# A fused cross-attention and mixture-of-experts kernel: another order of the attention loop's work on TensorE, VectorE and ScalarE

## The chip, the cores and the metric

The kernel runs on one core of a Trainium2 chip. The metric is device time in microseconds of one launch, and the median of several launches is what kernels are compared by.

## What is computed

Two residual blocks over `x` of shape (8, 256, 256), that is 8 batches of 256 tokens with 256 features. The first is an mLSTM-like cross-attention with 8 heads of 32 features; the second is a soft mixture of 16 experts with 16 slots each.

```python
# attention, per batch and head; q = layernorm(x), k = v = ctx
itilde, ftilde = gates(q, k, v)                      # linear, (heads, seq)
csum   = cumsum(log_sigmoid(ftilde))
Dtilde = csum[i] - csum[j] + itilde[j]   for j <= i, else -inf
D      = exp(Dtilde - max_j Dtilde)                  # the decay matrix
C      = (q @ k.T) * D / sqrt(32)
H      = (C @ v) / (max(|sum_j C|, exp(-max_d)) + 1e-6)
x      = x + groupnorm_per_head(H) * gn_w + gn_b
# ffn: soft mixture of experts
xn     = layernorm(layernorm(x)); logits = unit(xn) @ unit(mu)
dispatch, combine = softmax over tokens, softmax over slots
x      = x + combine @ expert_mlp(dispatch.T @ xn)
```

## The kernel before, in words

Every engine runs a program written out by hand; semaphores join them, and nothing reorders an engine's own list. The order of the calls at the end of each engine's function is thus the order of its work.

**Three stages.** In the first (to about 38 us) inputs arrive, `x` is normalised and transposed, and the gate rows are made for the first four batches. The second is the attention loop, to about 176 us. The third is the mixture of experts, software-pipelined over batches, and the writing of the output.

**The attention loop.** It runs over v = 0..15, where v = 2b + c: batch b, and c is one of two chunks of 128 tokens. For each v:

- `args(v, half)` on TensorE, for 4 heads each: two bf16 products (L716, L718) put the exponents of the decay matrix in PSUM bank 4. ScalarE's `decay(v, half)` (L537) takes the exponential into `DEC`. As the bank is single, the next `args` waits for that `decay` (semaphore `dec_sb`).
- `scores(v)` (L752) puts q k-transposed of all 8 heads into banks 0 to 3. VectorE's `cmul(v)` (L1131) multiplies it with the decay. The next `scores` waits for this `cmul` (`c_sb`), since the banks are single too.
- `pv(b, c)` (L791, and L786 for c = 1) multiplies by the values into bank 6. For chunk 1 the contribution of all of chunk 0 enters as a state: `state(b)` computes, ahead of it, keys by values (L767) and a row factor (L772) in bank 7; VectorE's `kv(b)` (L1116) masks the first and `qf(b)` (L1123) multiplies the second into q. Both fill buffers that alternate with b.
- `transposed(b)` on ScalarE copies bank 6 and its square to SBUF (`HTS` L546, `SQT` L547); `recon(b, c)` on TensorE (L808, L811) turns them back, one batch later; `heads(b, c)` (L554) copies the result out.
- `post_a`, `post_b`, `lstats`, `lnorm` on VectorE, with `head_rs` (L447) and `lnrs` (L460) on GpSimd between them, form the head norm, the residual and the next layer norm, two and three batches behind.

`warm(n)` (L740) is a product whose result nobody reads: 128 by 512, into the bank that `recon` writes next. There is one ahead of each `recon`, so two a batch.

**Gate rows.** VectorE's `gate_rows_a/b` and `split_rows` make them for four batches at once (g = 0 and 1), with ScalarE's `softplus(g)` (L511 Exp, L513 Ln) between and `token_rows(g)` after. SyncE's queue then brings each batch's rows into `MROW` (3 transfers, L316) and `GROW` (2 transfers, L319), which `args` reads. `unit_mu()` (L1083, L1085) prepares a weight of the third stage.

**Order of the calls before.** TensorE, iteration v: scores(v+1), args(v+2, 0), recon(b-1, c), pv(b, c), args(v+2, 1), and for c = 0 state(b+1). VectorE, batch b: cmul(2b), post_a(b-2), kv(b+1), qf(b+1), lnorm(b-3), cmul(2b+1), post_b(b-2), lstats(b-2).

## Time and profile before

| what | value |
|---|---|
| median of 3 runs | 261.34 us (260.73 to 265.87) |
| the profiled execution | 260.07 us, its span 258.4 us |
| TensorE matmul busy | 213.3 us, 83% of the span |
| TensorE weight load busy | 143.8 us, 56% |
| VectorE busy | 144.4 us, 56% |
| ScalarE busy | 101.2 us, 39% |
| GpSimd busy | 82.9 us, 32% |
| granted TensorE clock, mean | 0.901 of full speed |
| chain that ended last | TensorE 69%, VectorE 13%, ScalarE 8%, issue 5% |

Busy shares are averages over stages with different limits. The span is what the trace covers; the profiled execution's own time is 1.67 us longer. A row of the timeline gives an instruction's start, its length, engine, source line and operation, what it writes and reads, and in brackets the idle time of its engine before it with what ended it. TensorE's records overlap by a little, so the price of a step is read from start to start.

### The profile page before, as it was taken

How to read it: one execution, taken by the hardware profiler on the slowest of the kernel's cores; microseconds unless marked ns; L12 is line 12 of the kernel's file. 1: busy time of each engine (PE TensorE's matmuls, PEld its weight loads, DVE VectorE, ACT ScalarE, POOL GpSimd, SP SyncE). 2: the span in 40 equal slices, each digit the busy share in tenths (PEclk: the TensorE clock that was granted, in tenths of full speed). 3: DMA queues.
4: the chain of work that ended last, by engine and by line, in shares of the span. 5: the costliest groups of instructions: out<-in, count | busy, mean ns of one | idle time of the engine just before them, and what ended most of it. 6: DMA issues, size and time to landing. Idle time of an engine off the chain costs nothing.

```text
span 258.4 us, 4203 instructions
## 1 busy us (share of the span) xinstructions
PE 213.3 (83%) x1515; PEld 143.8 (56%) x1515; DVE 144.4 (56%) x377; ACT 101.2 (39%) x242; POOL 82.9 (32%) x123
## 2 busy tenths in 40 slices
PE   0499999988696978695985959889769999779994
PEld 0366657434355535363553536557548988566663
DVE  2799994280854511915609146752998667225552
ACT  4184771319031142051160421445767876260000
POOL 5477886200041125261371531871550100000000
PEclk9999999999589557598696895999999999999999
DMA  5985930000100000000000000000000000001223
GB/s 161 313 253 109 210 64 4 9 1 21 28 3 3 4 4 0 3 2 2 3 4 0 0 3 0 0 4 0 1 0 3 0 0 4 0 3 41 84 82 122
DMA packets 14182, 9.96 MB, mean 39 GB/s; under 512 B 5561, under 2 KB 14145, under 8 KB 14161
## 3 DMA queue, kind: packets, MB, share of 16 engines
q1 hardware_dynamic: 14160, 9.69, 14.4%
q8 instruction: 12, 0.20, 0.3%
q14 instruction: 10, 0.07, 0.1%
HBM read 7.39 MB, written 2.10 MB: 37 GB/s over the span
## 4 chain that ended last, share of the span: by engine, by line
PE 69%; DVE 13%; ACT 8%; issue 5%; DMA 2%; SPq 2%; ACTq 0%; DVEq 0%
PE PS L740 10%; PE PS L971 6%; PE PS L682 5%; PE PS L881 4%; PE PS L752 4%; PE PS L718 4%; PE PS L716 4%; PE PS L791 4%; PE PS L808 4%; PE PS L834 3%; PE PS L959 3%; PE PS L786 3%; PE PS L811 2%; PE PS L772 2%; PE PS L767 2%
## 5 line engine op out<-in xcount | busy, mean ns | idle before, releaser
L447 POOL TENSOR_TENSOR SM<-SM,neghalf 128x16 f32<-128x16 f32 x8 | 23.8, 2971 | 36.9 <-DVE SM L1153 36.9
L740 PE MATMUL PS<-QKT,ident 128*128 128x512 f32 x40 | 29.1, 817 | 3.3 <-ACT SQT L547 3.2
L1116 DVE TENSOR_TENSOR KVS<-PS,blockmask 128x256 f32<-128x256 f32 x8 | 3.4, 424 | 50.2 <-PE PS L772 50.2
L752 PE MATMUL PS<-QKT 32*128 32x128 f32 x256 | 16.0, 363 | 16.0 <-DVE D L1131 8.4
L537 ACT ACTIVATE D<-PS 128x512 f32<-128x512 f32 x16 | 9.5, 596 | 33.6 <-PE PS L718 29.5
L752 PEld LDWEIGHTS PS<-QKT 32*128 32x128 f32 x256 | 12.2, 243 | 18.8 <-DVE D L1131 9.8
L537 ACT ACTIVATE C<-PS 128x512 f32<-128x512 f32 x16 | 9.5, 595 | 33.1 <-PE PS L718 33.1
L460 POOL TENSOR_TENSOR SS<-SS,neghalf 128x2 f32<-128x2 f32 x8 | 6.6, 829 | 43.6 <-DVE SS L1180 43.6
L808 PEld LDWEIGHTS PS<-RP,HTS 128*128 128x128 f32 x64 | 13.1, 253 | 11.5 <-issue 11.5
L554 ACT COPY HB<-PS 128x272 f32<-128x272 f32 x16 | 6.2, 386 | 28.3 <-PE PS L811 28.3
L682 PE MATMUL PS<-QKT,WZ 128*64 128x256 f32 x64 | 16.2, 401 | 0.0
L834 PE MATMUL PS<-MU,QKT 128*128 128x256 f32 x64 | 15.3, 381 | 0.6 <-ACT QKT L581 0.6
L971 PE MATMUL PS<-QKT,VE 128*128 128x256 f32 x64 | 15.7, 390 | 0.0
L716 PE MATMUL PS<-late,identb 128*128 128x512 bf16 x30 | 13.3, 444 | 2.8 <-ACT D L537 2.4
L493 ACT COPY QKT<-PS 128x512 f32<-128x512 f32 x16 | 8.8, 588 | 14.4 <-PE PS L672 14.4
L971 PEld LDWEIGHTS PS<-QKT,VE 128*128 128x128 f32 x64 | 11.6, 189 | 4.2 <-issue 2.5
L718 PE MATMUL PS<-MROW,GROW 15*128 15x512 bf16 x30 | 13.3, 443 | 0.0
L834 PEld LDWEIGHTS PS<-MU,QKT 128*128 128x128 f32 x64 | 11.8, 190 | 2.3 <-issue 0.8
L808 PE MATMUL PS<-RP,HTS 128*128 128x132 f32 x64 | 12.9, 338 | 0.0
L740 PEld LDWEIGHTS PS<-QKT,ident 128*128 128x128 f32 x40 | 7.4, 230 | 9.3 <-ACT SQT L547 4.8
L336 POOL TENSOR_TENSOR VE<-C,VM 128x248 f32<-128x248 f32 x16 | 10.8, 696 | 5.0 <-DVE VM L1010 5.0
L1300 DVE SCALAR_TENSOR_TENSOR QKT<-PS,RCI,Q 128x256 f32<-128x256 f32 x16 | 7.0, 479 | 9.3 <-PE PS L971 9.3
(183 smaller groups left out, 479.5 us busy)
## 6 DMA issues: line engine op xcount, KB each, us to landing
X<-in_x SPq DMA_DIRECT2D x8, 256.0 KB, 4.6
C<-in_ctx SPq DMA_DIRECT2D x16, 128.0 KB, 4.3
W<-in_L_ffn_w SPq DMA_DIRECT2D x4, 512.0 KB, 8.8
out<-QKT SPq DMA_DIRECT2D x8, 256.0 KB, 2.1
MROW<-MHL SPq DMA_DIRECT2D x24, 4.0 KB
MU<-in_L_ffn_mu SPq DMA_DIRECT2D x1, 256.0 KB, 4.3
GROW<-GHL SPq DMA_DIRECT2D x16, 6.0 KB
B2R<-in_L_ffn_b SPq DMA_DIRECT2D x16, 16.0 KB, 1.7
```

What stands on the lines that cost most here:

```text
L336: pool.tensor_tensor(VE[:, NC * b + c, :, 0:HD - 1], CX[c][:, b].rearrange("p (h v) -> p h v", h=H)[:, :, 0:HD - 1], VM[:, NC * b + c].uns ...
L447: pool.tensor_tensor(SM[:, u, 4], SM[:, u, 3], neghalf[:], ALU.pow).then_inc(gn_rs, 1)
L537: act.activation(DEC[b % 2][:, c, half:H:2, :], PS[:, 6 if v == 0 and half == 1 else 4, :].rearrange("p (h i) -> p h i", h=HPC), ACT.Exp). ...
L682: mm = pe.matmul(PS[0:2 * GH, 2 + g, 0:SEQ], WZ[:, k, w:w + 2 * GH], QKT[:, NC * b:NC * b + NC, k, :], start=(b % GB == 0 and k == 0), sto ...
L716: pe.matmul(PS[:, 4, :].rearrange("p (j i) -> p j i", j=HPC), identb[:], late[:].unsqueeze(1).to_broadcast([P, HPC, P]), start=True, stop= ...
L718: pe.matmul(PS[:, 4, :].rearrange("p (j i) -> p j i", j=HPC), GROW[r0:r0 + KR, half, c * P:(c + 1) * P], MROW[r0:r0 + KR, HPC * half:HPC * ...
L740: pe.matmul(PS[:, 5, :], ident[:], QKT[:, NT - 1].rearrange("p k n -> p (k n)"), start=True, stop=True)
L752: mm = pe.matmul(PS[:, r, hh * P:(hh + 1) * P], QKT[rows, v, DC + hh, :], QKT[rows, v, hh, :], start=True, stop=True)
L791: mm = pe.matmul(PS[HD * r:HD * r + HD, 6, (2 * c + hh) * P:(2 * c + hh + 1) * P], VE[:, NC * b + c, HPC * hh + r, :], DEC[b % 2][:, c, 2 ...
L808: pe.matmul(PS[:, 5, hh * HW:(hh + 1) * HW], HTS[:, c, hh, :], RP[:, hh].rearrange("p r x -> p (r x)"), start=True, stop=True)
L834: mm = pe.matmul(PS[:, 1, c * ES:(c + 1) * ES], XNT[:, b % 2, k, c * P:(c + 1) * P], MU[:, k], start=(k == 0), stop=(k == DC - 1))
L971: mm = pe.matmul(PS[:, 4 + b % 2, c * D:(c + 1) * D], ECT[:, b, k, c * P:(c + 1) * P], SO[:, b % 2, k], start=(k == 0), stop=(k == EC - 1))
```

## The change

The state and its row factor become two functions on TensorE: `state(b)` writes keys by values and signals `kv_ps`; `factor(b)` follows one iteration later and signals the new `f_ps`. On VectorE `kv(b+1)` moves behind `cmul(2b+1)`, and `qf(b)` comes after `cmul(2b)` of its own batch. On TensorE the order in an iteration is now args(v+2, 0), scores(v+1), pv(b, c), recon(b-1, c), args(v+2, 1), then state(b+1) for c = 0 or factor(b+1) for c = 1. `HTS` and `SQT` get two buffers, and `transposed(b)` runs ahead of `heads(b-1, 1)`. `recon` issues its unread product only for c = 0. `softplus(1)` moves from behind the loop's first `transposed` call to between the first four `decay` calls, `gate_rows_b(1)` and `split_rows(1)` and `token_rows(1)` come earlier, `unit_mu` later, `sqn` into the other chunk. The two `GROW` transfers of batch 0 go from SyncE's queue to ScalarE's. `LS` and `CS` share memory with `RES`.

TensorE before, from iteration 6 (b = 3, c = 0) on; L752 is scores, L716 and L718 args, L740 the unread product, L808 and L811 recon, L791 pv, L767 and L772 the state and its factor:

```order
125 L752 MATMUL PS<-QKT 128x128 x8
126 L716 MATMUL PS<-late,identb 128x512
127 L718 MATMUL PS<-MROW,GROW 128x512
128 L740 MATMUL PS<-QKT,ident 128x512
129 L808 MATMUL PS<-RP,HTS 128x132 x2
130 L811 MATMUL PS<-RS,SQT 128x4 x2
131 L791 MATMUL PS<-C,VE 32x128 x8
132 L716 MATMUL PS<-late,identb 128x512
133 L718 MATMUL PS<-MROW,GROW 128x512
134 L767 MATMUL PS<-VE,EK 128x128 x2
```

TensorE of the change, an iteration with c = 1 between two others; L720 and L722 are args, L756 scores, L794 and L799 pv, L817 and L820 recon, L780 the factor, L769 the state of the iteration before:

```order
109 L769 MATMUL PS<-VE,EK 128x128 x2
110 L720 MATMUL PS<-late,identb 128x512
111 L722 MATMUL PS<-MROW,GROW 128x512
112 L756 MATMUL PS<-QKT 128x128 x8
113 L794 MATMUL PS<-QF,KVS 128x128
114 L799 MATMUL PS<-D,VE 32x128 x4
115 L794 MATMUL PS<-QF,KVS 128x128
116 L799 MATMUL PS<-D,VE 32x128 x4
117 L817 MATMUL PS<-RP,HTS 128x132 x2
118 L820 MATMUL PS<-RS,SQT 128x4 x2
119 L720 MATMUL PS<-late,identb 128x512
120 L722 MATMUL PS<-MROW,GROW 128x512
```

The args of the chunk after next stand ahead of scores, recon stands behind pv and has no unread product here, and the factor no longer follows the state directly.

VectorE before, around the second cmul (L1131) of a batch; L1116 is kv, L1123 qf, L1197 lnorm, L1161 and L1167 post_b:

```order
143 L1144 SCALAR_TENSOR_TENSOR SM<-HB 128x16
144 L1147 SCALAR_TENSOR_TENSOR SM<-SM,TT 128x16
145 L1150 SCALAR_TENSOR_TENSOR SM<-SM 128x16
146 L1153 SCALAR_TENSOR_TENSOR SM<-HB,SM 128x16
147 L1116 TENSOR_TENSOR KVS<-PS,blockmask 128x256
148 L1123 TENSOR_TENSOR QF<-QKT,PS 128x256
149 L1197 SCALAR_TENSOR_TENSOR QKT<-QKT,SS,BET 128x256 x2
150 L1131 TENSOR_TENSOR D<-PS,D 128x1024
151 L1161 TENSOR_TENSOR NRM<-HB,SM 128x512
```

VectorE of the change at the same place; L1145 is cmul, L1137 qf, L1130 kv, L1211 lnorm, L1175 post_b:

```order
141 L1145 TENSOR_TENSOR D<-PS,D 128x1024
142 L1137 TENSOR_TENSOR QF<-QKT,PS 128x256
143 L1158 SCALAR_TENSOR_TENSOR SM<-HB 128x16
144 L1161 SCALAR_TENSOR_TENSOR SM<-SM,TT 128x16
145 L1164 SCALAR_TENSOR_TENSOR SM<-SM 128x16
146 L1167 SCALAR_TENSOR_TENSOR SM<-HB,SM 128x16
147 L1211 SCALAR_TENSOR_TENSOR QKT<-QKT,SS,BET 128x256 x2
148 L1145 TENSOR_TENSOR D<-PS,D 128x1024
149 L1130 TENSOR_TENSOR KVS<-PS,blockmask 128x256
150 L1175 TENSOR_TENSOR NRM<-HB,SM 128x512
```

The masking of the state (kv) has moved behind the second cmul.

ScalarE of the change where the loop begins; L537 is decay, L511 and L513 softplus:

```order
18 L611 DMA GROW<-GHL 12x1x256 x2
19 L537 ACTIVATE D<-PS 128x4x128 x2
20 L511 ACTIVATE JNK<-JNK 32x256
21 L513 ACT_TABLE_LOAD
22 L513 ACTIVATE JNK<-JNK,ones 32x256
23 L537 ACT_TABLE_LOAD
24 L537 ACTIVATE D<-PS 128x4x128 x2
25 L537 ACTIVATE C<-PS 128x4x128 x3
```

Before, eight decays stood in a row there, and softplus with its two table loads came behind the first HTS and SQT.

The diff, without the moves of declarations:

```diff
--- before.py
+++ after.py
@@ -140,8 +139,8 @@
         EK = sb("EK", [P, 2, H, HD])
         KVS = sb("KVS", [P, 2, 2, HPC * HD])
         QF = sb("QF", [P, 2, DC, P])
-        HTS = sb("HTS", [P, NC, 2, P])
-        SQT = sb("SQT", [P, NC, 2, P])
+        HTS = sb("HTS", [P, 2, NC, 2, P])
+        SQT = sb("SQT", [P, 2, NC, 2, P])
         HB = sb("HB", [P, 2, NC, 2 * HW + H])
         SM = sb("SM", [P, 2, 5, NC * H])
         NRM = sb("NRM", [P, 2, NC, D])
...
@@ -314,7 +314,7 @@
                 r0 = RB * (b % 2)
                 for a in range(NS):
                     sp.dma_start(MROW[r0 + a:r0 + a + 1], MHL[hb, b // GB, a, :]).then_inc(rows_in[b % 2], 16)
-                for k in range(2):
+                for k in range(2 if b else 0):
                     hk = slice(H * (b % GB) + HPC * k, H * (b % GB) + HPC * k + HPC)
                     sp.dma_start(GROW[r0 + NS:r0 + KR, k, :], GHL[hk, b // GB]).then_inc(rows_in[b % 2], 16)
                 if b == GB - 1:
@@ -541,10 +541,10 @@
             def transposed(b):
 
                 act.wait_ge(hd_ps, NC * b + NC)
-                if b >= 1:
-                    act.wait_ge(rec_ps, NC * b)
-                act.copy(HTS[:].rearrange("p c k i -> p (c k i)"), PS[:, 6, :]).then_inc(hts_sb, 1)
-                act.activation(SQT[:].rearrange("p c k i -> p (c k i)"), PS[:, 6, :], ACT.Square).then_inc(hts_sb, 1)
+                if b >= 2:
+                    act.wait_ge(rec_ps, NC * (b - 1))
+                act.copy(HTS[:, b % 2].rearrange("p c k i -> p (c k i)"), PS[:, 6, :]).then_inc(hts_sb, 1)
+                act.activation(SQT[:, b % 2].rearrange("p c k i -> p (c k i)"), PS[:, 6, :], ACT.Square).then_inc(hts_sb, 1)
 
             def heads(b, c):
 
@@ -605,25 +605,29 @@
                     act.copy(SIN[k][:, :, b, :], PS[:, 5, k * ES:(k + 1) * ES].rearrange("p (e s) -> p e s", e=E)).then_inc(slot_sb, 1)
 
 
-            for v in range(2):
-                decay(v, 0)
-                decay(v, 1)
+            act.wait_ge(rows_one, 1)
+            act.wait_ge(split, 2 * NS)
+            for k in range(2):
+                act.dma_start(GROW[NS:KR, k, :], GHL[HPC * k:HPC * k + HPC, 0]).then_inc(rows_in[0], 16)
+            decay(0, 0)
+            decay(0, 1)
+            softplus(1)
+            decay(1, 0)
+            decay(1, 1)
             for v in range(NT):
                 b, c = divmod(v, NC)
                 if v + 2 < NT:
                     decay(v + 2, 0)
+                if v == 3:
+                    token_rows(1)
+                if c == 1:
+                    transposed(b)
                 if b >= 1:
                     heads(b - 1, c)
                 if v + 2 < NT:
                     decay(v + 2, 1)
-                if v == 5:
-                    token_rows(1)
-                if c == 1:
-                    transposed(b)
-                    if v == 1:
-                        softplus(1)
-                    if b >= 3:
-                        sqn(b - 3)
+                if c == 0 and b >= 3:
+                    sqn(b - 3)
 
             for k in range(NB + 5):
                 if k <= 1:
@@ -760,19 +764,23 @@
                     pe.wait_ge(ve_ones, 1)
                     pe.wait_ge(rep_sb, 1)
                 if b >= 1:
-                    pe.wait_ge(kv_sb, b)
                     pe.wait_ge(qf_sb, b)
-                g, n = b // GB, H * (b % GB)
                 for hh in range(2):
-                    pe.matmul(PS[:, 7, (2 + hh) * P:(3 + hh) * P],
+                    mm = pe.matmul(PS[:, 7, (2 + hh) * P:(3 + hh) * P],
                               EK[:, b % 2, hh * HPC:(hh + 1) * HPC, :],
                               VE[:, NC * b, hh * HPC:(hh + 1) * HPC, :].rearrange("p h v -> p (h v)"),
                               start=True, stop=True)
+                mm.then_inc(kv_ps, 1)
+
+            def factor(b):
+                if b >= 1:
+                    pe.wait_ge(kv_sb, b + 1)
+                g, n = b // GB, H * (b % GB)
                 for hh in range(2):
                     mm = pe.matmul(PS[:, 7, hh * P:(hh + 1) * P],
                                    REP[:, n + HPC * hh:n + HPC * hh + HPC, :].rearrange("r h v -> r (h v)"),
                                    ROWS[:, g, 3, :], start=True, stop=True)
-                mm.then_inc(kv_ps, 1)
+                mm.then_inc(f_ps, 1)
 
             def pv(b, c):
                 pe.wait_ge(c_sb, NC * b + c + 1)
@@ -803,12 +811,13 @@
                     pe.wait_ge(rowsT_sb, 2)
                 if b == 2 and c == 0:
                     pe.wait_ge(rowsT_sb, 4)
-                warm(1)
+                if c == 0:
+                    warm(1)
                 for hh in range(2):
-                    pe.matmul(PS[:, 5, hh * HW:(hh + 1) * HW], HTS[:, c, hh, :],
+                    pe.matmul(PS[:, 5, hh * HW:(hh + 1) * HW], HTS[:, b % 2, c, hh, :],
                               RP[:, hh].rearrange("p r x -> p (r x)"), start=True, stop=True)
                 for hh in range(2):
-                    mm = pe.matmul(PS[:, 5, 2 * HW + HPC * hh:2 * HW + HPC * hh + HPC], SQT[:, c, hh, :], RS4[:],
+                    mm = pe.matmul(PS[:, 5, 2 * HW + HPC * hh:2 * HW + HPC * hh + HPC], SQT[:, b % 2, c, hh, :], RS4[:],
                                    start=True, stop=True)
                 mm.then_inc(rec_ps, 1)
 
@@ -896,6 +905,7 @@
             args_direct(1)
             scores(0)
             state(0)
+            factor(0)
             pe.wait_ge(rowsT_sb, 2)
             warm(1)
             args(1, 0)
@@ -903,17 +913,20 @@
             args(1, 1)
             for v in range(NT):
                 b, c = divmod(v, NC)
+                if v + 2 < NT:
+                    args(v + 2, 0)
                 if v + 1 < NT:
                     scores(v + 1)
-                if v + 2 < NT:
-                    args(v + 2, 0)
+                pv(b, c)
                 if b >= 1:
                     recon(b - 1, c)
-                pv(b, c)
                 if v + 2 < NT:
                     args(v + 2, 1)
-                if c == 0 and b + 1 < NB:
-                    state(b + 1)
+                if b + 1 < NB:
+                    if c == 0:
+                        state(b + 1)
+                    else:
+                        factor(b + 1)
                 if v < 2:
                     warm(1)
                 if v == 5:
...
@@ -1110,6 +1123,7 @@
             def kv(b):
                 dve.wait_ge(kv_ps, b + 1)
                 if b == 0:
+                    dve.wait_ge(f_ps, 1)
                     dve.wait_ge(const_step, 4)
                 if b >= 2:
                     dve.wait_ge(ho_ps, b - 1)
@@ -1117,7 +1131,7 @@
                                   blockmask[:].unsqueeze(1).to_broadcast([P, 2, HPC * HD]), ALU.mult).then_inc(kv_sb, 1)
 
             def qf(b):
-                dve.wait_ge(kv_ps, b + 1)
+                dve.wait_ge(f_ps, b + 1)
                 if b >= 2:
                     dve.wait_ge(ho_ps, b - 1)
                 dve.tensor_tensor(QF[:, b % 2], QKT[:, NC * b + 1, 0:DC, :],
@@ -1225,26 +1239,26 @@
                 dve.tensor_copy(ED[:, b % 2].rearrange("p c e -> p (c e)"), PS[:, 3, :]).then_inc(ed_sb, 1)
 
 
-            kv(0)
-            qf(0)
             for b in range(NB):
                 cmul(NC * b)
-                if b == 2:
-                    split_rows(1)
+                if b == 0:
+                    kv(0)
+                qf(b)
+                if b == 1:
+                    gate_rows_b(1)
                 if b == 3:
                     token_cols(1)
                 if b >= 2:
                     post_a(b - 2)
-                if b + 1 < NB:
-                    kv(b + 1)
-                    qf(b + 1)
                 if b >= 3:
                     lnorm(b - 3)
                 cmul(NC * b + 1)
-                if b == 0:
+                if b + 1 < NB:
+                    kv(b + 1)
+                if b == 1:
+                    split_rows(1)
+                if b == 2:
                     unit_mu()
-                if b == 1:
-                    gate_rows_b(1)
                 if b >= 2:
                     post_b(b - 2)
                     lstats(b - 2)
```

## Rows read from the trace of the kernel before

**Rows 1.** The page's part 2: granted TensorE clock in 40 slices of 6.46 us, tenths.

```profile
PEclk9999999999589557598696895999999999999999
```

**Rows 2.** All waits: who waited for whom, us in total, times, longest.

```profile
DVE KVS L1116 <- PE PS L772: 50.2, 8, 7.9
```

**Rows 3.** Timeline, batch 4, VectorE and the scores behind it: start us, us.

```profile
118.88 0.42 DVE L1116 TENSOR_TENSOR KVS<-PS,blockmask 128x256 f32<-128x256 f32 x1 [6.94 <-PE PS L772]
...
119.55 0.88 DVE L1197 SCALAR_TENSOR_TENSOR QKT<-QKT,SS,BET 128x256 f32<-128x256 f32 x2
...
120.34 1.22 DVE L1131 TENSOR_TENSOR D<-PS,D 128x1024 f32<-128x1024 f32 x1
...
121.48 0.68 DVE L1161 TENSOR_TENSOR NRM<-HB,SM 128x512 f32<-128x512 f32 x1
...
121.61 1.24 PE L752 MATMUL PS<-QKT 32*128 32x128 f32 x16 [2.77 <-DVE D L1131]
...
124.80 1.22 DVE L1131 TENSOR_TENSOR C<-PS,C 128x1024 f32<-128x1024 f32 x1
```

**Rows 4.** Timeline, TensorE, the rest of that batch at full clock.

```profile
127.19 0.47 PE L786 MATMUL PS<-QF,KVS 128*128 128x128 f32 x2
...
128.72 0.39 PE L716 MATMUL PS<-late,identb 128*128 128x512 bf16 x1
...
130.20 0.38 PE L716 MATMUL PS<-late,identb 128*128 128x512 bf16 x1 [0.33 <-ACT C L537]
...
131.09 1.12 PE L740 MATMUL PS<-QKT,ident 128*128 128x512 f32 x2 [0.19 <-ACT SQT L547]
...
132.05 0.61 PE L808 MATMUL PS<-RP,HTS 128*128 128x132 f32 x4
...
132.94 0.64 PE L791 MATMUL PS<-C,VE 128*32 128x128 f32 x16
...
133.51 0.39 PE L716 MATMUL PS<-late,identb 128*128 128x512 bf16 x1
...
134.15 0.71 PE L767 MATMUL PS<-VE,EK 128*128 128x128 f32 x4
...
134.79 0.71 PE L772 MATMUL PS<-ROWS,REP 32*128 32x128 f32 x4
...
138.27 1.24 PE L752 MATMUL PS<-QKT 32*128 32x128 f32 x16 [2.77 <-DVE C L1131]
```

**Rows 5.** Timeline, TensorE, an earlier scores at full clock.

```profile
53.89 0.73 PE L752 MATMUL PS<-QKT 32*128 32x128 f32 x16 [0.92 <-DVE D L1131]
```

**Rows 6.** Timeline, ScalarE: second decay; then softplus with its table load.

```profile
42.69 0.60 ACT L537 ACTIVATE D<-PS 128x512 f32<-128x512 f32 x1 [1.78 <-PE PS L734]
...
59.52 1.28 ACT L513 ACT_TABLE_LOAD   x1
...
60.81 0.51 ACT L513 ACTIVATE JNK<-JNK,ones 32x256 f32<-32x256 f32 x1
```

**Rows 7.** Timeline, SyncE's queue: the GROW transfers of batch 0.

```profile
42.31 1.38 SPq L319 DMA_DIRECT2D GROW<-GHL  x2
```

**Rows 8.** Timeline, VectorE: the two operations of unit_mu.

```profile
53.76 1.74 DVE L1083 RECIPROCAL MUN<-MUN 128x256 f32<-128x256 f32 x1
...
55.53 0.69 DVE L1085 TENSOR_TENSOR MU<-MU,MUN 128x512 f32<-128x512 f32 x1
```

**Rows 9.** Timeline, TensorE, from the last scores to the third stage.

```profile
162.84 0.83 PE L752 MATMUL PS<-QKT 32*128 32x128 f32 x16
...
164.89 1.12 PE L740 MATMUL PS<-QKT,ident 128*128 128x512 f32 x2 [1.22 <-ACT SQT L547]
...
171.92 1.13 PE L740 MATMUL PS<-QKT,ident 128*128 128x512 f32 x2 [1.20 <-ACT SQT L547]
...
176.62 1.68 PE L834 MATMUL PS<-MU,QKT 128*128 128x256 f32 x7
```

**Rows 10.** Timeline, GpSimd: head_rs in batch 4.

```profile
128.68 2.90 POOL L447 TENSOR_TENSOR SM<-SM,neghalf 128x16 f32<-128x16 f32 x1 [3.05 <-DVE SM L1153]
```

More of the change, by code:

```diff
@@ L94, in xattn_ffn @@
         GHL = sb("GHL", [GH, 2, NS, SEQ], BF16)
-        RES = sb("RES", [GH, 2, SEQ])
         IND = sb("IND", [P, 2, HPC])
@@ L131, in xattn_ffn @@
         FA = JNK[0:2 * GH]
-        LS = sb("LS", [GH, SEQ])
-        CS = sb("CS", [GH, SEQ])
+        RES = sb("RES", [GH, 2, SEQ])
+        LS, CS = RES[:, 0], RES[:, 1]
         G = sb("G", [P, 2, SEQ])
@@ L198, in xattn_ffn @@
         res_step = sem("res_step")
+        f_ps = sem("f_ps")
         qf_sb = sem("qf_sb")
@@ L1039, in gate_rows_b @@
                 dve.wait_ge(sig_l, g + 1)
-                dve.scalar_tensor_tensor(out=LS[:], in0=GT[GH:], scalar=0.0, in1=FA[GH:], op0=ALU.min,
+                dve.scalar_tensor_tensor(out=LS, in0=GT[GH:], scalar=0.0, in1=FA[GH:], op0=ALU.min,
                                          op1=ALU.subtract).then_inc(st, 1)
                 dve.wait_ge(st, n + 3)
-                dve.tensor_tensor_scan(CS[:], ones[0:GH, 0:1].to_broadcast([GH, SEQ]), LS[:], 0.0,
+                dve.tensor_tensor_scan(CS, ones[0:GH, 0:1].to_broadcast([GH, SEQ]), LS, 0.0,
                                        ALU.mult, ALU.add).then_inc(st, 1)
                 dve.wait_ge(st, n + 4)
-                dve.tensor_tensor(G[0:GH, g], GT[0:GH], CS[:], ALU.subtract).then_inc(st, 1)
+                dve.tensor_tensor(G[0:GH, g], GT[0:GH], CS, ALU.subtract).then_inc(st, 1)
                 dve.wait_ge(st, n + 5)
@@ L1054, in gate_rows_b @@
                     dve.wait_ge(tok_rows, 3)
-                dve.tensor_tensor(CM[:], CS[:], M[:, g], ALU.add).then_inc(st, 1)
+                dve.tensor_tensor(CM[:], CS, M[:, g], ALU.add).then_inc(st, 1)
             def split_rows(g):
```

## The prediction, made before the changed kernel was run

> **What bounds the kernel now.** I read the page first: TensorE is busiest, but its granted clock falls only in the middle of the run [rows 1], which is the attention loop. Before and after it the clock is full. So the loop is where time can be had, and the question is what TensorE waits for there. The list of waits names VectorE's kv as the operation that waits longest on TensorE's state products, eight times, 50.2 us in all [rows 2]. That idleness costs nothing by itself; what matters is what stands behind kv in VectorE's list. The timeline of batch 4 shows it [rows 3]. kv starts at 118.88, as soon as TensorE is done with the state and its factor, which are the last things in TensorE's iteration. Behind kv stand qf, lnorm (119.55) and only then the second cmul (120.34), for which the next scores wait. TensorE stands idle for 2.77 us, until 121.61. The same 2.77 us recur at 138.27 [rows 4]. The cmul needed neither kv nor lnorm; it is a closed circle of two lists in order.
>
> The idle stretch has a second price. The scores behind it take 1.24 us, while an earlier scores took 0.73 [rows 3, 5]. TensorE then runs at the lower of its two clocks (1.2 instead of 2.4 GHz) until pv begins at 127.19 [rows 4]. So 121.61 to 127.19, 5.58 us, holds scores, args, unread product and recon. I price these at full clock below: 0.73 + 0.64 + 0.96 + 0.89 = 3.22 us. The factor is 1.73, and 2.4 us are lost. A batch takes 16.66 us (121.61 to 138.27).
>
> **Prices at full clock, start to start.** From rows 4: unread product 0.96 (131.09 to 132.05); recon 0.89 (to 132.94); pv of chunk 0 0.57 (to 133.51); one args 0.64 (to 134.15); state 0.64 (to 134.79); factor 0.64, of the same form; pv of chunk 1 1.53 (127.19 to 128.72). Scores 0.73 [rows 5].
>
> **The circle goes.** After the change the second cmul stands ahead of kv, so scores no longer wait for the state. kv is needed only by pv of its chunk 1 and by the factor, which come most of an iteration later. What is late next is the single bank of args. TensorE had scores between two args of the same bank and still waited 0.33 us for the decay [rows 4]. Now a state or a factor of about the same length stands there, so I take 0.3 us in each iteration.
>
> An iteration with c = 0 is then two args 1.28, scores 0.73, pv 0.57, unread product 0.96, recon 0.89, state 0.64 and the gap 0.3, together 5.37. One with c = 1 has pv at 1.53 and no unread product, again 5.37. TensorE becomes the bound at 10.74 us a batch instead of 16.66. The unread product that goes is worth its full 0.96 now, since nothing else is late in its place. The gaps of 0.3 us are smaller than the 0.92 ahead of the full-clock scores [rows 5], so I expect the full clock. Recon without a product before it could show its first weight load: 0 to 0.2 us a batch; I take 0, the nearest row being recon behind the product, where no load shows.
>
> **Does VectorE keep up?** From kv on it has kv 0.34 (0.42 less the overlap), post_b and lstats 3.32 (121.48 to 124.80) and cmul 1.22 [rows 3], 4.9 us. Between the end of a state and the scores that need this cmul TensorE has gap, args, scores, pv, recon, args, factor, gap and args: 0.3 + 0.64 + 0.73 + 1.53 + 0.89 + 0.64 + 0.64 + 0.3 + 0.64 = 6.3 us. So 1.4 us are left. Once they are not: in batch 2 unit_mu stands there, 1.74 and 0.69 us [rows 8]. Then 7.3 us of VectorE stand against 6.3 and 0.3 for the transposes of the second row group. I charge 1.4 us for both.
>
> **The start.** SyncE's queue sheds two issues, 1.38 us [rows 7], and so starts batch 1's rows earlier; ScalarE takes them over. They delay only the first decay, which has until the second at 42.69. Here I charge nothing; were the cover gone it would be 1.4 us. Behind the second decay (ends 43.29) softplus now stands: Exp and Ln at 0.51 each and two loads at 1.28 [rows 6], 3.58 us. The third decay ends at 47.5. The next args take 0.32 to the second half of the pair, and 1.16 from there to the next args (that is the 0.33 wait with scores between), so the first iteration starts at 49.0. The loop no longer pays for them at 59.5. The gate rows of the second group move ahead with softplus: they now lie in VectorE's slack of batch 1, and their transposes come an iteration and a half after token_rows. The two squares of sqn only change the chunk, on an engine that is busy 39% of the span; both cost nothing here, and if that cover were gone, about what head_rs has to spare (below).
>
> In rows 6 Ln starts at 60.81, 0.01 us after the load ended, so this load carries nothing behind it. The Trainium skill, in "ScalarE: Activation LUTs", section "What ACT_TABLE_LOAD costs", gives about 1.28 us for the load and another 1.38 us of drain for every switch. By this rule the two switches would put the start 2.8 us later and the forecast at 224; the row speaks against it.
>
> **The sum.** Iteration 0 has no recon: 1.28 + 0.73 + 0.57 + 0.64 + 0.96 = 4.18, iteration 1: 1.28 + 0.73 + 1.53 + 0.64 + 0.96 = 5.14. Twelve at 5.37 make 64.4, and 1.4 for batch 2. 49.0 + 4.2 + 5.1 + 64.4 + 1.4 = 124.1 for the last scores, which stood at 162.84 [rows 9]: 38.7 us earlier. From there to the third stage (176.62) two of the unread products go, 1.9 us. The waits for SQT of 1.22 and 1.20 us go too [rows 9]. The first goes since two buffers let ScalarE run ahead. Of the second I keep 0.3. That makes 4.0 us. The third stage is unchanged, and its engines come to it with the same work left. So 42.7 us, and 260.07 - 42.7 = 217.4 for an execution like the profiled one. I add 2.4 for one fall of the clock, at the start (gaps of 0.4 and 0.8 us close together) or at the 1.1 us of unit_mu. The median before was 1.3 above the profiled execution. The forecast is 221 us.
>
> Bounds of this case: no fall of the clock and no gap ahead of args give 221 - 2.4 - 4.2 = 214, and 212 with the batch 2 term gone too. Three falls and 0.2 us more per batch give 227.
>
> **Rivals.** (A) The clock falls in every batch though the long gap is gone, because small gaps remain. For it: one gap of 2.77 us was enough for the low clock [rows 3, 4], and no row here says what many short ones do. Against it: 0.92 and 0.33 us were followed by full clock [rows 4, 5]. Price: seven more falls, 17 us: 238. The Trainium skill says, in "TensorE: Matmul & The Clock Gate", section "A second HAM failure mode: psum-queue depth-cycling", that frequent small idles between groups of matmuls can make the clock swing up and down. This kernel would be such a case by that rule. Chance 0.12.
>
> (B) VectorE and GpSimd become the bound. post_b waits for head_rs, 2.90 us on GpSimd [rows 10], behind post_a. post_a ends some 1.3 us into the even iteration and kv of its end comes at 5.4, so head_rs has 1.1 us to spare. If GpSimd's list is late by more than that and the 1.4 us of VectorE, each batch grows. For 2 us in seven batches: 235. Chance 0.08.
>
> (C) Slower than before: without two idle stretches but also with half the unread products, TensorE stays at the low clock through the loop. Its 84.9 us (49.0 to 133.9) at 1.73 become 146.9, and the third stage starts at 195.9 instead of 176.62: 281 with the median's 1.3. It decides from the point where 58 us of full-clock work are done at the low clock (58 x 0.73 = 42.7), about two thirds of the loop. In the rows here the low clock begins behind gaps of 2.77 us. Chance 0.03.
>
> (D) The change doesn't do what it says: pv still waits for a kv that is now later, and the same 2.8 us move from scores to pv. kv of the next batch is issued over 2 us before its pv, which speaks against it. Only the unread products and the softplus would be won: 8 + 2 us and 250; with half of it under 2%: chance 0.04, of which 0.02 within 2%.
>
> **How the numbers follow.** The main case has 0.73. The range from 212 to 235 holds it and (B), and leaves (A) and the slower ones out but for a part of (A) with fewer falls. A measurement of this kernel can tell 2%, about 5 us, from no change. Faster by more: 0.73 + 0.12 + 0.08 + 0.02 = 0.95; within: 0.02; slower: 0.03.
>
> **What would show it.** The granted clock in the middle of the run at 9 nearly throughout; the wait of scores for cmul gone except once near 80 us; start to start of the state products 10.4 to 10.8 us; the last scores near 124 and the third stage's first product near 134; softplus between decays at 43 to 47 us with Ln right behind its load. The prediction is wrong if the low clock returns in every batch, or if VectorE's cmul again ends TensorE's waits in most batches.

## The result and the profile after

The changed kernel takes 217.59 us (median of 4 runs, 214.11 to 218.9) against 261.03 us before (4 runs, 260.18 to 265.87): a ratio of 0.8275, 95% interval 0.8169 to 0.8381. The profiled execution took 217.11 us with a span of 215.4 us. The forecast was 221 us with a range of 212 to 235. Each experiment below has its own runs of the kernel before beside it, on the same chip, and its ratio is against them; the ratios rest on the faster executions of both kernels and the medians on all, so the two can differ by 1 or 2%.

The page of the changed kernel, its span, busy times and the granted clock in 40 slices of 5.4 us:

```profile
span 215.4 us, 4171 instructions
...
PE 187.6 (87%) x1499; PEld 132.1 (61%) x1499; DVE 144.5 (67%) x377; ACT 101.0 (47%) x242; POOL 86.2 (40%) x123
...
PEclk9999999996799995899999999999999999999998
```

The clock now falls at two places, about 50 and 82 us, instead of in the whole loop as in [rows 1]. TensorE's busy time fell by 26 us though only 8 unread products of 0.96 us went: the rest is work that ran at full clock instead of half.

The list of waits (total, times, longest), from 44 to 136 us: VectorE's kv still waits for the state, but 14.5 us in 7 times instead of 50.2 in 8 [rows 2], and TensorE waits for cmul only twice, 2.1 us:

```profile
DVE KVS L1130 <- PE PS L769: 14.5, 7, 3.5
...
PE PS L720 <- ACT D L537: 2.8, 5, 1.0
...
PE PS L756 <- DVE C L1145: 2.1, 2, 1.6
```

The timeline of a steady stretch, TensorE only (start us, length us; L720 and L722 args, L756 scores, L794 and L799 pv, L817 and L820 recon, L744 unread product, L769 state):

```profile
94.18 0.38 PE L720 MATMUL PS<-late,identb 128*128 128x512 bf16 x1 [0.33 <-ACT D L537]
...
98.23 0.71 PE L769 MATMUL PS<-VE,EK 128*128 128x128 f32 x4
98.98 0.39 PE L720 MATMUL PS<-late,identb 128*128 128x512 bf16 x1
...
99.31 0.83 PE L756 MATMUL PS<-QKT 32*128 32x128 f32 x16
100.07 0.49 PE L794 MATMUL PS<-QF,KVS 128*128 128x128 f32 x2
...
101.62 0.72 PE L817 MATMUL PS<-RP,HTS 128*128 128x132 f32 x4
...
102.53 0.38 PE L720 MATMUL PS<-late,identb 128*128 128x512 bf16 x1
...
104.00 0.38 PE L720 MATMUL PS<-late,identb 128*128 128x512 bf16 x1 [0.46 <-ACT C L537]
...
109.14 0.82 PE L756 MATMUL PS<-QKT 32*128 32x128 f32 x16
```

A batch is 9.83 us (99.31 to 109.14), where it was 16.66 [rows 3, 4]. In this stretch TensorE's only gap is the one ahead of every second args, 0.33 to 0.46 us.

### The profile page after: what moved, and what is told of

Read it like the earlier page. It is cut to its first block, busy times and chain, and to the rows that moved or that the text cites. A ratio compares the mean times of both kernels' runs of the same rounds, so it can differ in the third digit from the quotient of the medians.

```text
span 215.4 us, 4171 instructions
## 1 busy us (share of the span) xinstructions
PE 187.6 (87%) x1499; PEld 132.1 (61%) x1499; DVE 144.5 (67%) x377; ACT 101.0 (47%) x242; POOL 86.2 (40%) x123
## 2 busy tenths in 40 slices
DMA packets 14181, 9.96 MB, mean 46 GB/s; under 512 B 5560, under 2 KB 14144, under 8 KB 14160
## 4 chain that ended last, share of the span: by engine, by line
PE 56%; DVE 27%; ACT 7%; issue 4%; DMA 2%; SPq 2%; ACTq 1%; DVEq 0%
PE PS L984 7%; PE PS L744 6%; PE PS L890 5%; PE PS L799 4%; PE PS L843 4%; PE PS L722 4%; PE PS L720 4%; PE PS L972 3%; PE PS L756 3%; PE PS L817 3%; DVE Q L1036 3%; ACT D L537 3%; PE PS L794 2%; DVE VM L1013 2%; PE PS L820 2%
## 5 line engine op out<-in xcount | busy, mean ns | idle before, releaser
L447 POOL TENSOR_TENSOR SM<-SM,neghalf 128x16 f32<-128x16 f32 x8 | 24.5, 3061 | 26.2 <-DVE SM L1167 26.2
L756 PE MATMUL PS<-QKT 32*128 32x128 f32 x256 | 14.1, 310 | 2.1 <-DVE C L1145 2.1
L744 PE MATMUL PS<-QKT,ident 128*128 128x512 f32 x24 | 15.2, 719 | 0.6 <-ACT HB L554 0.6
L686 PE MATMUL PS<-QKT,WZ 128*64 128x256 f32 x64 | 15.4, 385 | 0.0
L720 PE MATMUL PS<-late,identb 128*128 128x512 bf16 x30 | 11.9, 396 | 3.8 <-ACT D L537 2.8
L1145 DVE TENSOR_TENSOR D<-PS,D 128x1024 f32<-128x1024 f32 x8 | 9.8, 1219 | 7.5 <-PE PS L756 5.3
L537 ACT ACTIVATE C<-PS 128x512 f32<-128x512 f32 x16 | 9.5, 596 | 10.2 <-PE PS L722 9.7
L537 ACT ACTIVATE D<-PS 128x512 f32<-128x512 f32 x16 | 9.4, 595 | 9.2 <-PE PS L722 4.8
L817 PEld LDWEIGHTS PS<-RP,HTS 128*128 128x128 f32 x64 | 9.5, 199 | 6.1 <-issue 6.1
L1130 DVE TENSOR_TENSOR KVS<-PS,blockmask 128x256 f32<-128x256 f32 x8 | 3.4, 424 | 14.5 <-PE PS L769 14.5
L336 POOL TENSOR_TENSOR VE<-C,VM 128x248 f32<-128x248 f32 x16 | 10.8, 697 | 5.0 <-DVE VM L1023 5.0
L756 PEld LDWEIGHTS PS<-QKT 32*128 32x128 f32 x256 | 10.8, 201 | 2.7 <-DVE C L1145 2.6
L722 PE MATMUL PS<-MROW,GROW 15*128 15x512 bf16 x30 | 12.0, 399 | 0.0
L1145 DVE TENSOR_TENSOR C<-PS,C 128x1024 f32<-128x1024 f32 x8 | 9.7, 1217 | 3.1 <-PE PS L756 3.1
```

The source lines that it names most:

```text
L336: pool.tensor_tensor(VE[:, NC * b + c, :, 0:HD - 1], CX[c][:, b].rearrange("p (h v) -> p h v", h=H)[:, :, 0:HD - 1], VM[:, NC * b + c].uns ...
L447: pool.tensor_tensor(SM[:, u, 4], SM[:, u, 3], neghalf[:], ALU.pow).then_inc(gn_rs, 1)
L537: act.activation(DEC[b % 2][:, c, half:H:2, :], PS[:, 6 if v == 0 and half == 1 else 4, :].rearrange("p (h i) -> p h i", h=HPC), ACT.Exp). ...
L686: mm = pe.matmul(PS[0:2 * GH, 2 + g, 0:SEQ], WZ[:, k, w:w + 2 * GH], QKT[:, NC * b:NC * b + NC, k, :], start=(b % GB == 0 and k == 0), sto ...
L720: pe.matmul(PS[:, 4, :].rearrange("p (j i) -> p j i", j=HPC), identb[:], late[:].unsqueeze(1).to_broadcast([P, HPC, P]), start=True, stop= ...
L722: pe.matmul(PS[:, 4, :].rearrange("p (j i) -> p j i", j=HPC), GROW[r0:r0 + KR, half, c * P:(c + 1) * P], MROW[r0:r0 + KR, HPC * half:HPC * ...
```

## The experiments

Theory 1 is the prediction's: the place of kv in VectorE's list makes the gap, the gap brings the low clock, and without both TensorE is the bound. Its rivals give the gain to the unread products, the second buffer or TensorE's order, or hold that the clock falls anyway.

### The order of VectorE alone, on the kernel before

```diff
                 if b >= 2:
                     post_a(b - 2)
-                if b + 1 < NB:
-                    kv(b + 1)
-                    qf(b + 1)
                 if b >= 3:
                     lnorm(b - 3)
                 cmul(NC * b + 1)
+                if b + 1 < NB:
+                    kv(b + 1)
+                    qf(b + 1)
```

> The kernel before with one edit: on VectorE kv and qf of the next batch stand behind the second cmul and lnorm. All else is as before, with two unread products a batch and single buffers. Theory 1 (the order of VectorE's list makes the 2.8 us gap and the gap makes the low clock): both go, a batch falls from 16.7 to about 11.5 us, the run to 226 to 232 us. Theory 2 (the gain of the change comes from the shorter TensorE list and the second buffer, and the gap only moves to pv): 252 us or more, with the gap now ahead of pv.

Measured: 228.3 us (226.32 to 229.81), ratio 0.8677 (0.8602 to 0.8753). The wait ahead of scores is 0.28 us where it was 2.77 [rows 3, 4], and these scores are at full clock. Timeline, TensorE:

```profile
108.89 0.73 PE L752 MATMUL PS<-QKT 32*128 32x128 f32 x16 [0.28 <-DVE C L1131]
```

So moving two VectorE operations, kv and qf, behind lnorm and the second cmul, with nothing else, gives 34 of the 43 us. A batch now takes 11.10 us (97.79 to 108.89). Theory 1 holds, and theory 2 falls in this part: no gap of that size came up ahead of pv.

### The order of VectorE undone, on the changed kernel

```diff
+                if b + 1 < NB:
+                    kv(b + 1)
                 if b >= 3:
                     lnorm(b - 3)
                 cmul(NC * b + 1)
-                if b + 1 < NB:
-                    kv(b + 1)
```

> The changed kernel with one part undone: kv of the next batch stands ahead of lnorm and the second cmul again. Theory 1: between the end of the state and the scores VectorE has kv 0.34, lnorm 0.8 and cmul 1.2, 2.4 us in all, against 0.95 us of args and gap on TensorE: 1.5 us more in each of seven batches, 10 us, 227 us; if gaps of 1.5 us are enough to bring the low clock, 2.4 more a batch and 240 us. Theory 2 (the place of kv does not matter once state and factor are apart): 217 us.

Measured: 252.3 us (249.14 to 255.37), ratio 0.9545 (0.9466 to 0.9624), 12 us above the upper of the two figures by the median, and 9.5 us by its two faster runs. The gap is of the size worked out; the clock is not. The page's clock row (slices of 6.2 us), and TensorE's timeline around the first low stretch and around a later gap:

```profile
PEclk9999999999996555575575665799979999999998
```

```profile
75.49 0.73 PE L756 MATMUL PS<-QKT 32*128 32x128 f32 x16 [0.89 <-DVE D L1145]
76.15 0.80 PE L794 MATMUL PS<-QF,KVS 128*128 128x128 f32 x2
...
85.41 2.08 PE L744 MATMUL PS<-QKT,ident 128*128 128x512 f32 x2
...
103.97 2.08 PE L744 MATMUL PS<-QKT,ident 128*128 128x512 f32 x2
...
107.14 0.38 PE L720 MATMUL PS<-late,identb 128*128 128x512 bf16 x1
...
128.11 1.24 PE L756 MATMUL PS<-QKT 32*128 32x128 f32 x16 [1.69 <-DVE C L1145]
...
136.11 1.46 PE L756 MATMUL PS<-QKT 32*128 32x128 f32 x16
...
138.50 2.08 PE L744 MATMUL PS<-QKT,ident 128*128 128x512 f32 x2
...
141.48 0.38 PE L720 MATMUL PS<-late,identb 128*128 128x512 bf16 x1
```

The gap is 1.48 to 1.69 us in the last four batches. At 128.11 the clock is low from the scores behind it (1.24), still low one iteration later (1.46, no gap before it), and full only once the unread product and recon are nearly done (args 0.38 at 141.48 is the full-clock length). In the kernel before a fall of batch 4 lasted 5.6 us [rows 3, 4]; here it lasts some 13. The first one is longer still: it begins behind a wait of 0.89 us and lasts from 76 to 107 us, through the unread product at 85.41 and a further wait, of 1.48 us, until the next product. Two things differ from the kernel before at this place: one unread product less in a batch, and the order. The next three runs vary the product.

### The unread product alone

Twice a batch, as it was, on the changed kernel:

```diff
-                if c == 0:
-                    warm(1)
+                warm(1)
```

> The changed kernel with the unread product in every recon again (two a batch). Theory 1 (TensorE is the bound of the loop): 0.96 us in each of 8 batches, 7.7 us more, 225 us, the clock as it is. Rival: the product was hidden in waits, so 217 us. Rival: it holds the clock up, so both falls of the clock go and it comes to 220 us.

Measured: 218.65 us (218.45 to 224.01), ratio 0.8363 (0.8314 to 0.8412); granted clock 0.992 in the profiled execution, against 0.965 for the changed kernel. The scores at 101.35 and 112.03 are 10.68 us apart, 0.85 us more than 9.83, so the product costs nearly its length in each batch. But no fall came at 50 nor at 80 us, though the waits there were 0.78 and 0.79 us. The rival that the products hold the clock up fits best. It is not shown for each place, since the second product also took up part of the waits: in the changed kernel the one at 80 us is 1.65. The sum of the two effects is 1 us, less than the runs can tell apart.

Not at all, on the changed kernel (both lines removed):

> The changed kernel without any unread product in recon. Theory 1 (TensorE bound, clock held by the useful work): 7 to 8 us less, 210 us. Rival (the unread products hold the clock up): the low clock in every batch, 17 us more than the 8 won, 227 us. Rival (the decay's round trip or VectorE takes over): a gap grows in each batch and only 2 to 4 us are won, 214 us.

Measured: 235.67 us (234.94 to 237.21), ratio 0.9025 (0.8963 to 0.9086): 18 us slower than the changed kernel, with 7.7 us less work. Its clock row, and the busy time of the engines from 80 to 148 us (PE, PEld, DVE, ACT, POOL; then the granted clock):

```profile
PEclk9999999999999755555555555599889999999999
```

```profile
80.00:148.00 68.00, 67.27 (x447) 47.72 (x447) 39.03 (x94) 23.16 (x56) 34.17 (x31) 0.50 0.01 2
```

TensorE is busy 67.27 of 68.00 us and stays at the lower clock. The fall came at the 1.6 us wait of unit_mu, and the clock came back some 70 us later, with the third stage's first products. In this run the loop's useful work alone did not bring it back.

Only in c = 0, on the kernel before:

> The kernel before with its unread product only in recons of c = 0: that edit alone. Theory 1a (an unread product is the work that brings the clock back once a gap has taken it): with the 2.8 us gap still in every batch the low clock lasts longer, 7 us saved by the products and more than that lost, 265 us or slower. Rival (the product is mere length on TensorE): 254 us.

Measured: 274.71 us (265.4 to 278.84), ratio 1.0564 (1.0423 to 1.0705). The same edit that is one part of a 17% gain is a loss where the gap still is, of 5% by the ratio and of 2% in the fastest of its four runs, which is the profiled one. Its low stretches last longer behind the same gap of 2.77 us:

```profile
107.22 1.24 PE L752 MATMUL PS<-QKT 32*128 32x128 f32 x16 [2.77 <-DVE C L1132]
...
114.36 1.45 PE L752 MATMUL PS<-QKT 32*128 32x128 f32 x16
...
116.28 0.39 PE L718 MATMUL PS<-MROW,GROW 15*128 15x512 bf16 x1
116.62 1.13 PE L740 MATMUL PS<-QKT,ident 128*128 128x512 f32 x2
```

Low from 107.22 to about 116, where before it was 121.61 to 127.19 [rows 3, 4]. The end of this stretch speaks against the product as the only thing that brings the clock back: args is at its full-clock length at 116.28, ahead of the product, and the last product before it had been at 97.86. So 9 us of scores, args, recon and pv were enough here, where in the kernel without products 70 us were not.

### softplus back in its old place

```diff
             decay(0, 1)
-            softplus(1)
             decay(1, 0)
...
                     transposed(b)
+                if v == 1:
+                    softplus(1)
```

> The changed kernel with softplus(1) back behind the first HTS and SQT, where its Exp, two table loads and Ln (3.5 us) stand ahead of a decay. The start is 1 us earlier, but a wait of about 3 us of TensorE for that decay appears near 60 us and the clock falls behind it: 2 + 2.4 us more, 221 us. Rival (ScalarE has room there): 216 us, the start's gain alone.

Measured: 217.54 us (216.94 to 218.32), ratio 0.8336 (0.828 to 0.8392), no difference from the changed kernel. The wait came as worked out, 3.45 us, and the clock fell behind it (scores 0.97, unread product 2.08 long):

```profile
59.76 0.38 PE L721 MATMUL PS<-late,identb 128*128 128x512 bf16 x1 [3.45 <-ACT C L537]
...
60.07 0.97 PE L757 MATMUL PS<-QKT 32*128 32x128 f32 x16
...
61.98 2.08 PE L745 MATMUL PS<-QKT,ident 128*128 128x512 f32 x2
```

But the start had no fall now. I had added a fall behind the new wait and not taken away the one at the start, 2.4 us; the rest of the wait was paid by the earlier start. Behind both, these scores start at 60.07 where the changed kernel's start at 60.50. The softplus move by itself is worth about nothing.

### One buffer for the transposed heads

```diff
-                if b >= 2:
-                    act.wait_ge(rec_ps, NC * (b - 1))
+                if b >= 1:
+                    act.wait_ge(rec_ps, NC * b)
```

(and `HTS`, `SQT` read and written at index 0)

> The changed kernel with HTS and SQT single again: ScalarE's transposed(b) then waits for recon(b-1, 1), which now stands behind pv(b, 1). Theory 1: the decay behind it comes 0.7 us later, so a gap of about 0.8 us ahead of args in each batch, 5 us more and perhaps one fall of the clock more: 222 to 226 us. Rival (the second buffer is not used by this order): 217 us.

Measured: 222.92 us (221.06 to 224.86), ratio 0.8548 (0.846 to 0.8637). The wait ahead of args grows from 0.33 to 1.10 us, as worked out:

```profile
95.62 0.38 PE L720 MATMUL PS<-late,identb 128*128 128x512 bf16 x1 [1.10 <-ACT D L537]
```

A batch takes 10.60 us (scores at 95.93 and 106.53) where the changed kernel's takes 9.83.

### scores first again

```diff
-                if v + 2 < NT:
-                    args(v + 2, 0)
                 if v + 1 < NT:
                     scores(v + 1)
+                if v + 2 < NT:
+                    args(v + 2, 0)
                 pv(b, c)
```

> The changed kernel with scores ahead of args(v+2, 0) again. Theory 1: args then come 0.7 us later and no longer wait for the decay (0.3 us), but scores come 0.6 us earlier and meet a cmul that has less slack; the wait behind unit_mu grows from 1.65 to 2.3 us. In sum 0 to 2 us more, 216 to 220 us. Rival (the order of args is what removed the gap): the gap of scores is back in every batch, 230 us or more.

Measured: 215.64 us (215.43 to 217.84), ratio 0.8311 (0.8247 to 0.8376); its interval and the changed kernel's overlap. A batch takes 9.96 us (97.01 to 106.97), the wait of args is gone, and the wait behind unit_mu is 2.55 us. The rival, that this order had removed the gap, falls. That args now stand first is not what made the kernel faster.

### unit_mu where VectorE is idle

```diff
-                if b == 2:
+                if b == 0:
                     unit_mu()
```

> The changed kernel with unit_mu moved from batch 2 to batch 0 of VectorE's list, where VectorE waits for the second state. Theory 1: the 1.65 us wait of scores near 80 us goes, and with it the fall of the clock behind it (2.4 us or more), 212 to 214 us. Rival: the fall comes anyway at some other place of the loop since there is only one unread product a batch, 216 us.

Measured: 211.98 us (211.71 to 213.41), ratio 0.8133 (0.8073 to 0.8192): all four runs are below the fastest of the changed kernel (214.11). No wait and no fall near 80 us are left. By the medians, which come from two chips, it is 5.6 us below the changed kernel; by the ratios it is 3.7 us, and their intervals overlap a little. That the gap and its fall are gone is shown; the size of the gain is not sure.

The same with two more unread products at the loop's start (`warm(2)` ahead of args(1, 1), and one ahead of args(2, 0)):

> As a_mu_early, and two more unread products at the loop's start, where the changed kernel waits 0.99 and 0.78 us for decays behind softplus. Theory 1 (gaps bring the low clock): no fall at the start either, 210 to 212 us. Rival: the start's waits were followed by a low clock only by chance, and the products cost 0.2 us, so as a_mu_early.

Measured: 212.02 us (210.5 to 213.26), ratio 0.812 (0.8049 to 0.8192), the same as without. In the profiled execution the start has no fall, but one came behind 0.90 us of waiting near the loop's end, where a_mu_early waited 0.89 us and kept the full clock.

That kernel without any unread product in recon:

> As a_mu_fill, but without any unread product in recon. Theory a (an unread product only brings the clock back after a gap): without gaps the clock stays full, and TensorE's shorter list gives 204 us. Theory b (the useful work of the loop alone does not hold the clock): it falls without a gap and stays low to the end of the loop, 225 to 240 us.

Measured: 225.23 us (218.21 to 230.21), no ratio, as the runs lie too far apart. It does not separate the two theories, since a gap was left: with TensorE's list shorter VectorE's cmul is late once, and the clock falls behind that and stays low for some 54 us, to the third stage (nine slices of 5.6 us at 5, and parts of two more). Timeline and clock row:

```profile
85.92 0.73 PE L756 MATMUL PS<-QKT 32*128 32x128 f32 x16 [1.15 <-DVE D L1145]
...
91.72 1.46 PE L756 MATMUL PS<-QKT 32*128 32x128 f32 x16
```

```profile
PEclk9999999999999997555555555999699999999999
```

### Half a product

a_mu_early with a product of 256 columns instead of 512 in recon of c = 0:

```diff
                 if c == 0:
-                    warm(1)
+                    pe.matmul(PS[:, 5, 0:256], ident[:],
+                              QKT[:, NT - 1, 0:2].rearrange("p k n -> p (k n)"), start=True, stop=True)
```

> a_mu_early with an unread product half as long (256 columns) in recon of c = 0. Theory 1: TensorE is the bound, 0.48 us in each of 8 batches, 4 us less than a_mu_early, 208 us, as long as the clock holds. Rival (half a product is not enough to bring the clock back): after the fall at the start it stays low for tens of us, 220 us or more.

Measured: 216.02 us (211.8 to 219.09), ratio 0.8189 (0.8092 to 0.8287). The fastest run is as fast as a_mu_early, the others are slower. In the profiled one a wait of 0.51 us was followed by some 20 us at the low clock, through two of the short products:

```profile
86.73 1.24 PE L756 MATMUL PS<-QKT 32*128 32x128 f32 x16 [0.51 <-DVE D L1146]
88.91 1.22 PE L815 MATMUL PS<-QKT,ident 128*128 128x256 f32 x2
...
104.73 1.22 PE L815 MATMUL PS<-QKT,ident 128*128 128x256 f32 x2
108.85 0.82 PE L756 MATMUL PS<-QKT 32*128 32x128 f32 x16
```

## Why the prediction held, and where it did not

**The circle.** The step held: kv and qf behind cmul alone give 34 us on the kernel before, and undoing the move of kv costs 35 us on the changed one.

**The price of an iteration.** Forecast 5.37 us for both kinds; measured 4.80 (94.18 to 98.98) and 5.02 (98.98 to 104.00), so a batch is 9.83 and not 10.74, and the state products are 9.82 apart (98.23 to 108.05), below the 10.4 to 10.8 that I named as a sign. Two terms were too large. Args and scores take 1.09 us from start to start (98.98 to 100.07), where I summed 0.64 and 0.73, the latter being a record's length with its tail. And the wait for the decay was charged in each iteration but comes in every second one.

**The falls of the clock.** This term was too small. I charged one fall, 2.4 us, in one of two places; both had one. In the start, iterations 0 and 1 took 11.3 us (48.84 to 60.18) instead of 9.3. In the second place scores at 82.17 took 1.24 us behind a wait of 1.65 (forecast 1.1), and the low clock lasted to 87.8:

```profile
48.84 0.38 PE L720 MATMUL PS<-late,identb 128*128 128x512 bf16 x1 [0.78 <-ACT D L537]
...
60.18 0.38 PE L720 MATMUL PS<-late,identb 128*128 128x512 bf16 x1
...
82.17 1.24 PE L756 MATMUL PS<-QKT 32*128 32x128 f32 x16 [1.65 <-DVE C L1145]
...
87.78 0.38 PE L720 MATMUL PS<-late,identb 128*128 128x512 bf16 x1
...
123.66 0.73 PE L756 MATMUL PS<-QKT 32*128 32x128 f32 x16 [0.47 <-DVE C L1145]
...
133.65 1.89 PE L843 MATMUL PS<-MU,QKT 128*128 128x256 f32 x8
```

The last scores came at 123.66 (124.1 forecast) and the third stage at 133.65 (133.9). That these agree to half a microsecond is partly luck: the twelve iterations were 0.4 us shorter than I priced them, 5 us in all, and the two falls with the longer wait took 2.0 and 3.1 us more than the sum held there. So the 2.4 us that I added at the end for a fall came on top of a sum, 217.4, that already met the profiled execution, 217.11. With the 1.3 us between median and profiled execution, of which only 0.5 came, this is nearly the whole distance from 221 to 217.59.

The wait behind unit_mu was mis-sized by the same prices. VectorE's 7.3 us held (7.4 from the state's end at 74.76 to the scores at 82.17), but TensorE's work in that time took 5.8 us (74.76 to 80.52) and not the 6.6 summed. The sum there is also wrong in itself: 7.3 against 6.3 and 0.3 leaves a wait of 0.7 us, where 1.1 was named, and 1.0 for both, where 1.4 was charged. Two slips change nothing: twelve gaps of 0.3 are 3.6 and not the 4.2 of the lower bound, and 58 x 0.73 is 42.3.

**The unread product.** "Worth its full 0.96" is the step that failed. Its length is nearly right, 0.85 us a batch. But the product also helps to bring the clock back, which the prediction left out. Taking the last one away costs 18 us, giving the second one back costs 1 us.

**Rivals.** (B), VectorE and GpSimd as the bound, did not occur: kv waited 1.88 to 3.52 us for TensorE in the batches behind unit_mu. (D) did not occur. (A) and (C) did not occur either, but I held them too unlikely, and (C) for a wrong reason. I wrote that the low clock begins behind gaps of 2.77 us. The kernel before already showed it behind 1.98 us, and a stretch of 17 us, through one of its unread products and a wait of 1.71 us for the gate rows:

```profile
82.99 1.24 PE L752 MATMUL PS<-QKT 32*128 32x128 f32 x16 [1.98 <-DVE D L1131]
...
85.23 2.08 PE L740 MATMUL PS<-QKT,ident 128*128 128x512 f32 x2
...
96.69 2.08 PE L740 MATMUL PS<-QKT,ident 128*128 128x512 f32 x2
...
100.60 0.39 PE L716 MATMUL PS<-late,identb 128*128 128x512 bf16 x1
```

The other runs show it behind 1.69, 1.65 and 0.89 us, behind 0.99 and 0.78 close together, and behind 0.51 once. The changed kernel without its products is near (C): TensorE is busy at the low clock for 70 us. It is still faster than before, as a batch takes 14.98 us even so (scores at 92.30 and 107.28), against 16.66.

**softplus and its table loads.** Ln followed its load at once and decay the second load, as in [rows 6], so the start came at 48.84 with 49.0 forecast, and nothing of 2.8 us stood behind the loads:

```profile
43.59 1.28 ACT L513 ACT_TABLE_LOAD   x1
...
44.88 0.51 ACT L513 ACTIVATE JNK<-JNK,ones 32x256 f32<-32x256 f32 x1
...
45.41 1.28 ACT L537 ACT_TABLE_LOAD   x1
46.70 0.60 ACT L537 ACTIVATE D<-PS 128x512 f32<-128x512 f32 x1
```

The drain that the Trainium skill adds to each load ("ScalarE: Activation LUTs", section "What ACT_TABLE_LOAD costs") is not seen here either: 0.01 us lies between the load's end and the next operation. But the move itself turned out to be worth nothing, since it only shifts the place of the wait.

**Two buffers.** Costed at nothing beyond the end of the loop; undone, it costs 5 us. There I named no price for the case that they were missing in the new order, in which recon stands behind pv.

## What to carry to other kernels

Before counting engine time, look at what stands behind a long wait in the same engine's list: one operation that nobody needs soon can hold up the one that the bound engine waits for, and moving it may be most of the gain, here 34 of 43 us. Price a gap of TensorE with what it does to the clock behind it, and try removal of filler products on the kernel as it will be, since here the same removal was 14 us of loss with the gap (5 to 19 over its runs) and about 1 us of gain without, within the noise. After such a change look for the next single wait, as unit_mu here; one line was worth some 4 to 6 us.

## What the runs showed of the hardware

- TensorE can be at the lower clock while it is busy without a gap: 67.27 of 68.00 us at a granted clock of 0.50, in the changed kernel without unread products.
- How long the low clock lasts varies with the unread products and with how soon one follows the late scores: 5 to 6 us where it came 2.2 us behind them (121.61 before, 82.17 in the changed kernel), some 13 where it came 10.4 us behind (128.11 in a_kv_first), some 20 with half a product, 54 and 72 with none. No run varies that distance alone, and there are exceptions: three times one product was not enough (85.23 before, 85.41 in a_kv_first, 151.77 in b_one_product), and once the clock came back ahead of it (116.28 in b_one_product). The Trainium skill, in "TensorE: Matmul & The Clock Gate", section "A second HAM failure mode: psum-queue depth-cycling", says that frequent small idles between groups of matmuls can make the clock swing. These runs agree in part: it fell behind waits of 0.5 to 2.8 us, but waits of 0.33 to 0.46 us in each batch left it full from 88 to 124 us of the changed kernel, and in the no-product run it stayed low with next to no idle.
- The same wait did not always have the same effect: 0.79 us with two products a batch had none, 0.51 us with half a product had 20 us, and at one place of the loop 0.89 us had none (a_mu_early) and 0.90 us had a fall (a_mu_fill). What in the unread product brings the clock back, its length or its kind, was not separated, and it stays open whether a loop wholly without gaps would keep the full clock without it.
- Two transfers issued from ScalarE's queue took 1.92 us there, where SyncE's queue took 1.38 [rows 7].
